# One layer's MLP input on one core: element 0 taken through maximum and quantisation ahead of element 1

**Profiler page.** One profiled execution on the slowest core, in us unless ns is written; L12 is line 12 of the kernel. 1 busy time (PEld: TensorE's weight loads), 2 busy tenths in 40 slices (PEclk: granted clock), 3 DMA queues, 4 the chain that ended last, 5 costly groups with the idle time before them and its releaser, 6 DMA issues.

```text
span 255.2 us, 4495 instructions
## 1 busy us (share of the span) xinstructions
PE 177.8 (70%) x1634; PEld 105.5 (41%) x1642; DVE 176.1 (69%) x484; ACT 151.7 (59%) x335; POOL 78.7 (31%) x117
## 2 busy tenths in 40 slices
PE   0220244986757397755876968699999999788985
PEld 0100133553433142312643533366656655454753
DVE  0678777899987696697796359587878887242511
ACT  2565578676953466695526542467667766785341
POOL 7235442111551313378214786011001100102210
PEclk9999999999967979997999788689999999999999
DMA  5997000000000000000000331124000000000011
GB/s 152 391 427 322 0 1 0 3 0 0 1 0 1 0 3 0 0 1 0 0 3 27 100 89 37 33 34 66 4 2 4 3 4 4 2 3 0 3 41 41
DMA packets 4491, 11.51 MB, mean 45 GB/s; under 512 B 1267, under 2 KB 2644, under 8 KB 3828
## 3 DMA queue, kind: packets, MB, share of 16 engines
q1 hardware_dynamic: 3510, 10.04, 11.6%
q0 software_dynamic: 960, 1.19, 1.8%
HBM read 8.24 MB, written 0.52 MB: 34 GB/s over the span
## 4 chain that ended last, share of the span: by engine, by line
DVE 39%; PE 33%; ACT 9%; POOL 8%; issue 5%; DMA 3%; SPq 1%; DVEq 0%; ACTq 0%
DVE negmax L1256 9%; PE ps L1629 6%; PE ps L1389 4%; POOL uh L442 4%; PE ps L1659 3%; PE ps L1665 3%; PE ps L1569 2%; DMA cw<-in_cond_w 2%; PE ps L1510 2%; ACT xhat L658 2%; DVE u L1045 2%; PE ps L1609 2%; DVE mx L1148 2%; DVE bnst L869 2%; POOL rms L382 2%
## 5 line engine op out<-in xcount | busy, mean ns | idle before, releaser
L1256 DVE TENSOR_REDUCE negmax<-ps 128x1 f32<-128x384 f32 (+3 forms) x96 | 51.3, 594 | 15.5 <-PE ps L1571 15.4
L761 ACT ACTIVATE PT<-ps 128x1024 f32<-128x1024 f32 x40 | 39.6, 1033 | 20.6 <-PE ps L1615 20.3
L1400 PE MATMUL ps<-k_b 128*128 128x512 bf16 x119 | 31.7, 419 | 8.6 <-DVE prod L1194 4.4
L1569 PE MATMUL ps<-KS,QS 48*128 48x128 bf16 (+3 forms) x128 | 31.0, 316 | 1.2 <-DVE negmax L1256 0.9
L1609 PE MATMUL ps<-QS,KS 51*128 51x512 bf16 (+3 forms) x128 | 24.8, 314 | 1.9 <-DMA QS<-nmT 1.8
L1570 PE MATMUL ps<-k_b 64*128 64x128 bf16 x128 | 23.5, 225 | 0.0
L1400 PEld LDWEIGHTS ps<-k_b 128*128 128x128 bf16 x123 | 12.5, 107 | 25.4 <-issue 4.9
L382 POOL TENSOR_TENSOR rstd<-veps,mhalf 128x4 f32<-128x4 f32 x8 | 8.1, 1014 | 43.1 <-DVE veps L876 43.1
L1629 PE MATMUL ps<-PT,V 128*9 128x512 f32 (+3 forms) x256 | 20.0, 433 | 1.6 <-DVE attn L1266 1.6
L1571 PE MATMUL ps<-k_b 64*128 64x64 bf16 x128 | 21.1, 193 | 0.0
L382 POOL TENSOR_TENSOR rms<-vms,mhalf 128x4 f32<-128x4 f32 x10 | 10.2, 1026 | 29.2 <-DVE vms L1019 29.2
(11 more groups left out here) (211 smaller groups left out, 458.4 us busy)
## 6 DMA issues: line engine op xcount, KB each, us to landing
w<-in_wa SPq DMA_DIRECT2D x2, 1152.0 KB, 10.4
lw<-in_l_w SPq DMA_DIRECT2D x1, 1280.0 KB
brow<-in_bcast_rows SPq DMA_DIRECT2D x1, 1152.0 KB, 15.2
mw<-in_main_w SPq DMA_DIRECT2D x1, 1024.0 KB, 12.9
KS<-part POOLq DMA_DIRECT2D x12, 64.0 KB, 3.3
QS<-part SPq DMA_DIRECT2D x12, 64.0 KB
cw<-in_cond_w SPq DMA_DIRECT2D x1, 576.0 KB, 5.9
xs<-in_x SPq DMA_DIRECT2D x1, 512.0 KB, 7.6
```

The costliest lines, as they stand in the source:

```text
L761: nc.scalar.activation(PT[n % 2][:, s, :], bank(2 * (use % 2), 2), ACT.Exp).then_inc(S["p_ready"], 1)
L1256: V.tensor_reduce(negmax[n % 2][:, qt, h0:h0 + nh], bank(S_BANKS[k % 3])[:, 0:nh * w].rearrange("p (h w) -> p h w", w=w), AX.X, ALU.max, n ...
L1400: T.matmul(bank(bk), ident_b, k_b[:, 0:512], start=True, stop=True)
L1569: T.matmul(dst, QS[b][rows, h, tok(qt)], KS[b][rows, h, 0:w], start=True, stop=False)
```

**Starting point.**

| engine | busy us in 95 to 103 | busy us in 103 to 110 | busy us in 110 to 120 |
|---|---|---|---|
| PE | 6.12 | 5.35 | 4.68 |
| DVE | 5.74 | 4.57 | 9.04 |
| ACT | 5.13 | 4.61 | 8.19 |
| POOL | 2.37 | 2.20 | 9.65 |
| granted PE clock | 1.00 | 1.00 | 0.85 |

**Computes.**

```python
def _act_quant(x):
    scale = 127.0 / jnp.clip(jnp.max(jnp.abs(x), axis=-1, keepdims=True), 1e-05)
    return jnp.clip(jnp.round(x * scale), -128, 127) / scale

def _bitlinear(x, w, nw, b=None):
    xn = x * jax.lax.rsqrt(jnp.mean(jnp.square(x), axis=-1, keepdims=True) + 1e-08) * nw
    xq = xn + jax.lax.stop_gradient(_act_quant(xn) - xn)
    wq = w + jax.lax.stop_gradient(_weight_quant(w) - w)
    y = xq @ wq.T
    return y if b is None else y + b
...
x = x + g_msa[:, None, :] * attn_out
mlp_in = _layernorm(x) * (1 + sc_mlp[:, None, :]) + s_mlp[:, None, :]
x = x + g_mlp[:, None, :] * _hgrn_mlp(mlp_in, wm1, nm1, wm2, nm2)
```

**Change tried.**

- Element 0's product with `nm1` moves from GpSimd to VectorE, and its maximum follows at once.
- Element 1's normalised rows come from VectorE (`ln_apply`), not from ScalarE (`centre`); the bias that ScalarE's form needs falls away for it.
- VectorE quantises all four tiles of element 0, and no longer two with ScalarE doing the other two. Element 1 is still shared.
- Element 1's `nm1` product, maximum, mean and steps stand behind element 0's quantisation in VectorE's program.

```diff
@@ gpsimd
             for stage in range(3, 5):
-                if stage == 3:
-                    pool.wait_ge(S["mx_ready"], B + 1)
-                    nc.gpsimd.tensor_tensor(u3[0][:, 0, :, :], mx[0][:, :, :], over_tiles(brow_of("nm1")), ALU.mult
-                                            ).then_inc(S["ug_ready"], 1)
@@ scalar
-            for b in range(B):
-                centre(b, b + 1, S["xhat_mid"])
+            centre(0, 1, S["xhat_mid"])
             for b in range(B):
                 act.wait_ge(S["mx_ready"], B + b + 1)
                 squares(lambda t: mx[b][:, t, :], b, 3)
-            for b in range(B):
-                quantise(b, 3, u3[b][:, 0, :, :])
+            quantise(1, 3, u3[1][:, 0, :, :])
             for b in range(B):
                 to_columns(xq3[b][:, 1, :], bank(4 * b + 3), 8 + b)
@@ vector
-            for b in range(B):
-                dve.wait_ge(S["xhat_mid"], b + 1)
-                modulate(b, 3)
-                if b == 0:
-                    ln_bias(1, B + 2)
-            dve.wait_ge(S["mx_ready"], 2 * B)
-            then(V.tensor_tensor(u3[1][:, 0, :, :], mx[1][:, :, :], over_tiles(brow_of("nm1")), ALU.mult))
-            for b in range(B):
-                m_mean(b, 3)
-                if b == 0:
-                    dve.wait_ge(S["ug_ready"], 1)
+
+            def mlp_maximum(b):
+                dve.wait_ge(S["mx_ready"], B + b + 1)
+                then(V.tensor_tensor(u3[b][:, 0, :, :], mx[b][:, :, :], over_tiles(brow_of("nm1")), ALU.mult))
                 later(V.tensor_reduce(amax[b][:, 0, :], u3[b][:, 0, :, :], AX.X, ALU.max, apply_absolute_value=True))
+
+            dve.wait_ge(S["xhat_mid"], 1)
+            modulate(0, 3)
+            mlp_maximum(0)
+            ln_apply(list(range(NT, B * NT)), B + 2)
+            m_mean(0, 3)
+            modulate(1, 3)
             settle()
-            for b in range(B):
-                m_steps(b, 3)
-                m_quantise(b, 0, range(NT // 2))
-                m_scales(b, 3, ["wm1"])
+            m_steps(0, 3)
+            m_quantise(0, 0)
+            m_scales(0, 3, ["wm1"])
+            mlp_maximum(1)
+            m_mean(1, 3)
+            settle()
+            m_steps(1, 3)
+            m_quantise(1, 0, range(NT // 2))
+            m_scales(1, 3, ["wm1"])
@@ tensor
             for b in range(B):
                 pe.wait_ge(S["m_q"], 6 + b + 1)
-                pe.wait_ge(S["m_q_act"], B * NT + NT // 2 * (B + b + 1))
+                if b:
+                    pe.wait_ge(S["m_q_act"], B * NT + NT // 2 * (B + 1))
                 to_columns(bank(4 * b + 3), lambda t: u3[b][:, 0, t, :], S["m_tr"])
```

More of the change, by code:

```diff
@@ L135 @@
     "p_ready", "par_ready", "part0", "part1", "part2", "pr_pe", "prod_ready", "pv_pe", "pv_ready", "qk_pe",
-    "rest_ready", "picks_init", "picks_ready", "picked_pe", "picked_act", "picked_dve", "s_pe", "s_used", "sg_ready", "sig_ready", "silu_c", "st_pe", "stack_init", "stored", "ug_ready",
+    "rest_ready", "picks_init", "picks_ready", "picked_pe", "picked_act", "picked_dve", "s_pe", "s_used", "sg_ready", "sig_ready", "silu_c", "st_pe", "stack_init", "stored",
     "uhT_pe", "uh_raw", "uh_ready", "uh_ready_act", "v_ones", "v_pe", "v_ready", "w1_pe", "w2_pe", "w4_magic",
@@ L739, in _ @@
                 if b == 0:
-                    centre(1, B + 1, S["xhat_ready"])
+                    centre(1, 2, S["xhat_ready"])
                 for i in range(2):
```

**Predicted.** Bound: element 1's inverse step, gating GpSimd's eight products through ScalarE. VectorE's terms from 97.67 us sum to 10.2 us, 10.5 with handovers, so about 108.2 us, 2.0 us later than before: 258.2 us, range 257.2 to 259.2.

**Effect.** The edit cost 0.77% of the run time.

The changed kernel takes 258.62 us (median of 20 runs, 255.72 to 261.02) where the kernel before takes 256.13 us (median of 20 runs of the same comparison): a ratio of 1.0077, 95% interval 1.0045 to 1.0109, some 2.0 us slower. The ratio leaves disturbed executions out, the medians do not, and the profiled execution, 259.93 us, lies above its own median, so its whole span is not set against that of before; what follows is read in the stretch of the change.

What follows compares the result with a forecast made beforehand.

Steps and rivals of the forecast that it cites:

- That element 1 sets the time, and not element 0: Norm: ScalarE quantises its half of element 1 before copying even element 0 to `xq`, so element 1's inverse sets the time.
- The way to 254.9 us: Product's stage: element 0 alone sets its start, element 1 follows inside GpSimd's first operations; 1.3 us gained; faster, chance 0.05.
- The sum: VectorE's line from 97.67 us to element 1's inverse: 10.2 us, 10.5 with handovers, so about 108.2 us, 2.0 us later.
- Four quantised tiles: Term in VectorE's line, after element 0's steps: quantising four tiles takes 0.96 us, twice 0.48.
- the second root's exposure: Behind element 1's mean: GpSimd's root takes 1.0 us with nothing left for VectorE to do.
- placing the roots on the chain already before the change: Norm: its end is set by a chain through VectorE and GpSimd's small roots, then GpSimd's eight products, 9.88 us.
- That the end moves as much as GpSimd's start: GpSimd's eight products run without a break; whatever delays the first delays the end by as much.
- The forecast of 258.2 us: Whole kernel: 258.2 us, range 257.2 to 259.2; slower by over 0.3% with a chance of 0.87.

Runs made afterwards that it cites:

- the run with 6.54 us: The kernel before with only element 1's normalised rows moved to VectorE, ScalarE's part and bias left out: 256.69 us, ratio 1.0015.

**Why the prediction was right, and which of its steps was too simple.**

- **The cause.** The end follows the moment at which element 1's inverse step is ready, and the change puts that moment behind one long line on VectorE. It came 10.43 us after element 0's scale and shift began (the mark, from here on), where it was 8.54 us; GpSimd's eight products of the product's stage started 1.96 us later, and the kernel is slower by 2.0 us (ratio 1.0077). The largest single part of the 1.96 us is the root of element 1's mean square, which the new order leaves with nothing beside it: VectorE stood 1.19 us for it. With that mean alone sent ahead of element 1's weight product and maximum, GpSimd started 1.02 us earlier. With half of element 0's quantisation given back to ScalarE as well, GpSimd started another 0.39 us earlier. The last 0.55 us were not taken apart; VectorE's added product for element 0, 0.69 us, is in that line.
- **What the times of those two runs hold besides.** With the mean sent ahead the kernel took 256.50 us (ratio 1.0007), and with the quantisation shared as well 256.88 us (1.0013), though GpSimd still started 0.94 and 0.55 us later than before. In their profiles, one of each, the MLP's residual (the scaling of its result ahead of the sum with x) came 1.55 and 0.80 us later than before, counted from the mark, and 1.42 us came back behind it: from the residual to the second layer's first row maximum it was 18.66 us in both, at a granted TensorE clock of 1.00 in a stretch of it, against 20.08 us before, 20.09 us in the changed kernel and 20.07 us with more filler products (products that no output needs), all three at 0.74. So these two times do not size the root. The slowdown itself does not hang on that stretch, which is as long before the change as after it. Why the clock stood higher there in some runs stays open.
- **That element 1 sets the time, and not element 0.** The prediction read this from ScalarE's order, and it holds: element 0's transposes ended at 106.41 us and were taken at 108.80. With eight more filler products ahead of them they started 1.72 us later still, and neither GpSimd's start (14.00 against 14.07 us from the mark) nor the ratio (1.0070) moved. The way to 254.9 us that the prediction named, element 0's lead carried to the end, was closed: element 0's inverse did come 1.18 us earlier (6.23 us after the mark, 7.41 before), and nothing took it up.
- **The sum.** It gave the inverse at 108.2 us, and 108.17 was measured, so close partly by luck: some terms were off and made up for each other. Four quantised tiles took 0.88 us, not 0.96; the second root's exposure was 1.19 us with its handovers, not 1.0; and a wait of 0.24 us for the first root, which took 1.38 and not 1.0 us, was not foreseen. The prediction also begins by placing the roots on the chain already before the change. There they ran beside the maxima and element 0's steps, and the chain went from the second maximum straight to the steps on VectorE; only the new order puts both roots on it.
- **That the end moves as much as GpSimd's start.** This step was too simple. In the profiled execution the MLP's residual came 2.24 us later and not 1.96, counted from the mark, since the sixteen filler products ahead of the second product's transposes, 5.31 us of them, ended after the rows they precede were ready. In the run with more filler products ahead of element 0's transposes the chain went through GpSimd as before, and the residual came 1.86 us later, with GpSimd's start 1.89 us later. With element 1's mean sent ahead the sixteen took 5.75 us, and of the 1.02 us gained at GpSimd's start 0.69 us were left at the residual. The forecast of 258.2 us against 258.62 measured does not tell the two apart.
- **TensorE's clock.** It fell to 0.85 in 105 to 112 us, after TensorE had stood idle 2.63 us, and was 1.00 before the change. In this stretch it is not the cause: with that pause filled it was 1.00 again and the ratio 1.0070.

**What to carry to other kernels.**

When two halves take turns on one engine, look for the first instruction further on that needs both, in any engine's program order; only the later half's path counts, and hurrying the first half at its cost loses time. A small operation on another engine, here a root of 1.0 us, is free only while its neighbour still has work behind the request: send the request before the long operations, not after them. A move between engines has to be priced in its new company, since the same four row operations took 1.11 us in one order and 2.05 us in another. And a time that comes back need not be the edit's: compare the runs stretch by stretch, as 1.42 us of it came here from code that no edit touched.

**What the runs showed of the hardware that was not expected.**

VectorE and GpSimd can hold each other up. With GpSimd's product of two tensors running from 99.13 to 100.43 us, a VectorE operation on one tensor that began at 99.23 us took 1.284 us, while its three neighbours took about 0.335 us each and the same four took 1.11 us together with GpSimd idle. The profile counts this as busy time of VectorE, not as a wait; it shows in the maximum of a group beside its median. The other way round, GpSimd's root took 1.38 us where it began while VectorE ran an operation with two tensor inputs, and 1.01 us when VectorE stood still. The Trainium skill, "SBUF — State Buffer", section "Who interferes with whom", says that the two engines share a pair of SBUF ports, and that against a VectorE instruction in a mode that uses both port pairs, which `tensor_scalar` can enter, the pair goes to whichever issues first for its whole instruction while the other is blocked. The 1.284 us agree with that, though no run shows which mode the row operation ran in: it began 0.10 us after GpSimd's product and ended at 100.51 us, within 0.1 us of that product's end. The root does not show a whole instruction's block: it began 0.17 us into VectorE's operation of 0.69 us and lost 0.37 us, and VectorE's next operation with two tensor inputs, begun 0.55 us into the root, took its usual 0.69 us.

Filler products can come onto the path. Ahead of the second product's transposes the same sixteen took 5.01 to 6.54 us in the profiles of these kernels, and the chain that ended last runs through them where they took 5.31 us or more, but not where they took 5.08 (before) or 5.01. Their length goes with TensorE's clock: their weight loads start 0.43 us apart at first and about 0.2 us apart later, and the closer spacing held for the last eight loads before the change, for the last seven in the changed kernel, and for none in the run with 6.54 us. In the six microseconds from 10 us ahead of the residual the granted clock was 0.74, 0.72 and 0.58 in these three.
